# Square root and reciprocal in place of logarithm and exponential in the norms of a decoder, with a norm's squares and some products reordered

**Profiler page.** How to read it: one execution, slowest core, us unless ns; L and a number is a source line. 1 busy time by engine, 2 the same in 40 slices (tenths; PEclk the granted TensorE clock), 3 DMA queues, 4 the chain that set the end, 5 groups by cost and what they waited for, 6 DMA issues and landing times. The chain is left out here.

```text
span 4336.7 us, 40016 instructions
## 1 busy us (share of the span) xinstructions
PE 3493.1 (81%) x14699; PEld 1469.8 (34%) x14967; DVE 3340.8 (77%) x2930; ACT 1365.5 (31%) x2006; POOL 1277.1 (29%) x452
## 2 busy tenths in 40 slices
PE   5777759887899859887899858877899968974898
PEld 2222233333333333333333333323333333322444
DVE  5998469777899668778899758868799858867444
ACT  4666333124322233224322233213422143121101
POOL 1544204331344203342244303343244312332000
PEclk9888879898899979989799978989799978976899
DMA  4888302121122302222122201122122301210232
GB/s 154 303 319 315 148 22 81 68 83 54 66 73 73 119 16 73 68 82 69 58 74 73 110 32 66 67 82 78 44 73 73 124 32 59 73 58 15 73 102 75
DMA packets 72917, 393.38 MB, mean 91 GB/s; under 512 B 8080, under 2 KB 8208, under 8 KB 70288
## 3 DMA queue, kind: packets, MB, share of 16 engines
q1 hardware_dynamic: 69264, 384.44, 25.5%
q10 hardware_dynamic: 3456, 6.29, 0.4%
HBM read 320.45 MB, written 70.25 MB: 90 GB/s over the span
## 5 line engine op out<-in xcount | busy, mean ns | idle before, releaser
L261 PE MATMUL ps<-r,ring 128*128 128x512 bf16 (+2 forms) x1989 | 781.4, 393 | 45.1 <-POOL r L244 22.5
L1025 POOL TENSOR_TENSOR hh<-hh,bc 128x2048 f32<-128x2048 f32 x72 | 337.2, 4683 | 1070.9 <-DVE hh L950 1070.9
L258 PE MATMUL ps<-r,ring 128*128 128x512 bf16 (+1 forms) x1349 | 540.4, 401 | 107.6 <-DVE xc L990 38.4
L258 PE MATMUL ps<-xr,ring 128*128 128x512 bf16 x1536 | 607.4, 395 | 11.5 <-DMA ring<-wsplit 8.8
L262 PE MATMUL ps<-xr,ring 128*128 128x512 bf16 x1533 | 604.2, 394 | 2.6
L262 PE MATMUL ps<-r,ring 128*128 128x512 bf16 (+2 forms) x1355 | 542.5, 401 | 2.0
L910 ACT ACTIVATE da<-ps,params_sb 128x511 f32<-128x511 f32 x768 | 463.2, 691 | 72.1 <-PE ps L816 33.6
L1025 POOL TENSOR_TENSOR bc<-bc 128x2048 f32<-128x2048 f32 x64 | 299.5, 4679 | 375.6 <-DVE bc L950 375.6
L1025 POOL TENSOR_TENSOR r<-r,bc 128x2048 f32<-128x2048 f32 x56 | 263.2, 4701 | 327.3 <-DVE r L950 327.3
L950 DVE TENSOR_TENSOR_SCAN hh<-da,hh 128x2048 f32<-128x2048 f32 x72 | 330.5, 4590 | 1.5
L917 ACT ACTIVATE row<-ps 128x512 f32<-128x512 f32 x100 | 59.7, 597 | 764.7 <-PE ps L262 764.7
(11 more groups left out here) (241 smaller groups left out, 6367.4 us busy)
## 6 DMA issues: line engine op xcount, KB each, us to landing
ring<-wsplit SPq DMA_DIRECT2D x304, 768.0 KB, 4.3
r<-wstream SPq DMA_DIRECT2D x76, 768.0 KB, 7.4
wsplit<-ring SPq DMA_DIRECT2D x58, 768.0 KB, 4.5
wsplit<-r SPq DMA_DIRECT2D x18, 768.0 KB, 5.7
r<-xT SPq DMA_DIRECT2D x7, 1024.0 KB, 4.8
r<-gates_dram SPq DMA_DIRECT2D x3, 2048.0 KB, 8.4
bc<-guwT SPq DMA_DIRECT2D x4, 1024.0 KB, 7.1
out<-xr SPq DMA_DIRECT2D x4, 1024.0 KB, 3.9
```

What stands on the lines that cost most here:

```text
L258: mm = pe.matmul(out, w_hi, x_hi, start=start, stop=False)
L261: pe.matmul(out, w_hi, x_lo, start=False, stop=False)
L1025: pool.tensor_tensor(quartet(s), quartet(s), k.out_rows, ALU.mult).then_inc(read, 1)
```

**Timings so far.**

| | before |
|---|---|
| time, median of 3 runs | 4341.19 us (4337.18 to 4343.31) |
| profiled execution: its time, its span | 4338.52 us, 4336.7 us |
| busy: TensorE (PE) | 3493.1 us, 81% |
| busy: VectorE (DVE) | 3340.8 us, 77% |
| busy: ScalarE (ACT) | 1365.5 us, 31% |
| busy: GpSimd (POOL) | 1277.1 us, 29% |
| mean granted TensorE clock | 0.893 |

**Computes.**

```python
def _layernorm(x, axis=-1, eps=1e-05):
    m = jnp.mean(x, axis=axis, keepdims=True)
    v = jnp.var(x, axis=axis, keepdims=True)
    return (x - m) / jnp.sqrt(v + eps)
...
# inside the second layer's mixer: o is (tokens, 32 groups, 16)
mean = o.mean(-1, keepdims=True)
var = o.var(-1, keepdims=True)
on = (o - mean) * jax.lax.rsqrt(var + EPS) * gn_w + gn_b
o = on * (gh * jax.nn.sigmoid(gh))
...
x = _layernorm(x + _L0_attn_ref(x, ...))            # ln0, a selective scan
x = _layernorm(x + _L0_xattn_ref(x, side, ctx))     # ln1, two quantized products
x = _layernorm(x + _L0_ffn_ref(x, ...))             # ln2
x = _layernorm(x + _L1_attn_ref(x, ...))            # ln3, a gated recurrence with the group norm
x = _layernorm(x + _L1_xattn_ref(ctx, x, ...))      # ln4, a selective scan gated by silu(x)
x = _layernorm(x + _L1_ffn_ref(x, ...))             # ln5, a mixture of experts
```

**Patch.** In every norm the factor is the square root on ScalarE followed by VectorE's reciprocal, in place of the logarithm followed by an exponential with scale -0.5, both on ScalarE. The preloaded table is the square root's. In `close_batch` ln3's squares and roots are issued before and after the second to last silu of the next sequence, and two more of the products of the next sequence stand ahead of ln3's variances.

```diff
@@ -644,7 +644,7 @@
             s.silu(act, 1)
             tap(3)
             if norm:
-                norm.factors(act)
+                norm.roots(act)
             s.silu(act, 2)
             s.silu(act, 3)
             if here:
@@ -1031,8 +1031,8 @@
     def __init__(self, k, tag, parts, residual, mean_bank, var_bank, shared=False):
         self.shared = shared
         self.k, self.parts, self.residual, self.mean_bank, self.var_bank = k, parts, residual, mean_bank, var_bank
-        self.res, self.mean, self.cent, self.sq, self.var, self.ln, self.rs, self.out = [
-            k.sem(f"{tag}_{n}") for n in ("res", "mean", "cent", "sq", "var", "ln", "rs", "out")]
+        self.res, self.mean, self.cent, self.sq, self.var, self.root, self.rs, self.out = [
+            k.sem(f"{tag}_{n}") for n in ("res", "mean", "cent", "sq", "var", "root", "rs", "out")]
         self.factor = [k.row[:, h * HT:(h + 1) * HT] for h in range(2)]
 
     def half(self, region, h, pair):
@@ -1067,16 +1067,13 @@
                 act.wait_ge(self.cent, 2 * h + pair + 1)
                 act.activation(self.half(k.xr, h, pair), self.half(k.xc, h, pair), ACT.Square).then_inc(self.sq, 1)
 
-    def factors(self, act):
+    def roots(self, act):
         k = self.k
         act.wait_ge(self.sq, 4)
-        act.preload_act_table(ACT.Ln)
+        act.preload_act_table(ACT.Sqrt)
         for h in range(2):
             act.wait_ge(self.var, h + 1)
-            act.activation(self.factor[h], self.var_bank[h], ACT.Ln, bias=k.eps[:, 0:1]).then_inc(self.ln, 1)
-        for h in range(2):
-            act.wait_ge(self.ln, h + 1)
-            act.activation(self.factor[h], self.factor[h], ACT.Exp, scale=-0.5).then_inc(self.rs, 1)
+            act.activation(self.factor[h], self.var_bank[h], ACT.Sqrt, bias=k.eps[:, 0:1]).then_inc(self.root, 1)
 
     def sums(self, dve):
         for h in range(2):
@@ -1095,6 +1092,8 @@
     def scaled(self, dve):
         k = self.k
         for h in range(2):
+            dve.wait_ge(self.root, h + 1)
+            dve.reciprocal(self.factor[h], self.factor[h]).then_inc(self.rs, 1)
             dve.wait_ge(self.rs, h + 1)
             for pair in range(2):
                 dve.tensor_tensor(self.half(k.xr, h, pair), self.half(k.xc, h, pair), self.over(self.factor[h]),
@@ -1618,8 +1617,8 @@
     with ExitStack() as ctx:
         def sem(name):
             return k.sem(f"close_{name}")
-        mean, cent, sq, var, ln, rs, gat, nrm, out, gsplit, scaled = [
-            sem(n) for n in ("mean", "cent", "sq", "var", "ln", "rs", "gat", "nrm", "out", "gsplit", "scaled")]
+        mean, cent, sq, var, root, rs, gat, nrm, out, gsplit, scaled = [
+            sem(n) for n in ("mean", "cent", "sq", "var", "root", "rs", "gat", "nrm", "out", "gsplit", "scaled")]
         mixed, turned, zg, yz = [sem(n) for n in ("mixed", "turned", "zg", "yz")]
         logits, st, ex, exd, sgd, gates, rows_mm, rows_in, gmm, *gcopy = [
             sem(n) for n in ("logits", "st", "ex", "exd", "sgd", "gates", "rows_mm", "rows_in", "gmm", "gcopy_act", "gcopy_dve")]
@@ -1672,10 +1671,11 @@
                     s.low_product(pe, j)
             after_mixer.means(pe)
             if ahead:
-                s.low_product(pe, 2)
+                for j in range(2, 5):
+                    s.low_product(pe, j)
             after_mixer.variances(pe)
             if ahead:
-                for j in range(3, 7):
+                for j in range(5, 7):
                     s.low_product(pe, j)
             pe.wait_ge(after_mixer.out, 4)
             for c in range(4):
@@ -1738,19 +1738,19 @@
             for c in range(KM):
                 act.wait_ge(cent, c + 1)
                 act.activation(k.xc[:, c, :], o[:, c, :], ACT.Square).then_inc(sq, 1)
-            act.preload_act_table(ACT.Ln)
+            act.preload_act_table(ACT.Sqrt)
             act.wait_ge(var, 1)
-            act.activation(k.row[:], k.ps[:, 5, :], ACT.Ln, bias=k.eps[:, 0:1]).then_inc(ln, 1)
-            act.wait_ge(ln, 1)
-            act.activation(k.row[:], k.row[:], ACT.Exp, scale=-0.5).then_inc(rs, 1)
+            act.activation(k.row[:], k.ps[:, 5, :], ACT.Sqrt, bias=k.eps[:, 0:1]).then_inc(root, 1)
             if ahead:
                 s.silu(act, 2)
                 for j in range(3, J0):
                     s.first_tap(act, j)
-                    if j >= 4:
+                    if 4 <= j < J0 - 1:
                         s.silu(act, j - 1)
             after_mixer.squares(act)
-            after_mixer.factors(act)
+            if ahead:
+                s.silu(act, J0 - 2)
+            after_mixer.roots(act)
             if ahead:
                 s.silu(act, J0 - 1)
             for c in range(4):
@@ -1764,7 +1764,7 @@
             if ahead:
                 s.magnitude(act, 2)
                 s.magnitude(act, 3)
-            after_states.factors(act)
+            after_states.roots(act)
             if ahead:
                 s.exponential(act, 0)
             act.wait_ge(ex, 1)
@@ -1824,6 +1824,8 @@
                 dve.tensor_tensor(o[:, c, :], o[:, c, :], k.gg[:, c, :], ALU.mult).then_inc(gat, 1)
             if ahead:
                 s.other_taps(dve, 2)
+            dve.wait_ge(root, 1)
+            dve.reciprocal(k.row[:], k.row[:]).then_inc(rs, 1)
             dve.wait_ge(rs, 1)
             for c in range(KM + 1):
                 if c < KM:
```

**Outcome.** Slower: a run takes 0.81% more time than it did.

The changed kernel is slower: 4375.7 us, median of 4 runs (4368.03 to 4379.94), against 4339.18 us before (4 runs, 4336.85 to 4343.31). The ratio is 1.0081, 95% interval 1.0062 to 1.0100, or some 35 us. The predicted time was 4364 us.

The account below looks back on a forecast made before the run. Where nothing hides it, the serial chain from PE's variance through ScalarE's factor to VectorE's scaling was taken as the bound. Terms 19 + 5 + 11 - 6 - 6 = +23 us gave 4364 us, 8 times in 10 between 4346 and 4380.

Parts of the forecast that it names:

- The price of a reciprocal: On VectorE: about 6.2 ns an element, from narrow reciprocals, thus 1.7 us for 256 elements and 3.3 us for 512.
- the rival: On VectorE: wide reciprocals stream at 0.45 us per half, about 2.5 us off each norm, 4305 us; chance of faster 0.06.
- The separate norms: Norms outside the fused blocks: reciprocals in series with the scaling; with the final one, some 19 us over the batches.
- The last norm: Final norm of the run: root, two reciprocals and four multiplies take 6.5 us against 5.1, +1.4 us.
- ln0: Separate layer norm with VectorE busy on range reductions first: +2.2 us.
- ln1: Separate layer norm: about +0.8 us if the square root's table is already there.
- The group norm's sum: Group norm, 512 elements of reciprocal: +1.2 us each, 5 us in all.
- ln4: Scaling had no idle time before it: both reciprocals add 3.3 us in three batches, 1.4 in the last, +11 us.
- The gain in ln3: Earlier squares and products moved forward end it 2.4 us sooner in three batches; +1.4 in the last, -6 us.
- ln5: In the fused preparation: without exponential and load the silu behind it comes 2 us sooner, three times, -6 us.

**Why the prediction was right in its direction and came out 12 us low.**

The main cause is the wide reciprocal on VectorE, in series with the scaling that waits for it. With every reciprocal cut to one column (the values then scaled by the root of a constant), and all roots and table loads left in place, the kernel took 0.9905 of the time before (4298.38 us against 4341.88 us) instead of 1.0081: the reciprocals cost about 76 us, and what the rest of the change saves, about 41 us together, does not pay for them. The rest is the square root in place of logarithm, exponential and a load, and the moves: ln3's squares ahead of a silu, and two more products ahead of ln3's variances. With the moves alone, logarithm and exponential left as they were, the kernel took 0.9984 of the time before, 7 us less; whether they are worth the same beside the square root no run shows.

1. The price of a reciprocal was extrapolated from 128x2 and 128x8 (166 and 203 ns) to 1.7 us for 256 columns and 3.3 us for 512. It measured 1747 and 3353 ns. A multiply of 128x512 takes 0.68 us. The step held, and with it the rival fell that wide reciprocals stream at 0.45 us per half. That rival's own sum was wrong too: 2.5 us off each of 24 norms is 60 us, or 4281 us, and not 4305.

   The Trainium skill's page "VectorE: DVE Perf Modes" (section "First, the fixed hardware budget") says that a reciprocal is run as an iterated divide with a repeat count of 8. The trace agrees in so far as the 128x512 reciprocal takes 4.9 times as long as the multiply of that shape; no run here shows the count.

2. The separate norms were to lose 1.4 us each, because the two halves no longer overlap: the exponentials of both halves were done early on ScalarE, while the second reciprocal stands between the first scaling and the second on VectorE. The last norm grew by 1.48 us (from 12.87 to 14.34 us, first add to last multiply). The terms written down for it add up to 6.4 us and not to the 6.5 given, so they make +1.3; from first root to last multiply it measured 6.57. ln0 was to lose 2.2 us, as range reductions hold VectorE until after the root is ready, and lost 2.0 to 3.3.

3. For ln1 the prediction took only 0.8 us, if the square root's table was still there from the step before. That condition failed: the load in front of the root stands 24 times in the trace after, once in every layer norm, as before. In ln1 the last load before it had been the square root's own, for the quantized product (second sequence, ScalarE):

```profile
1608.38 1.28 ACT L1234 ACT_TABLE_LOAD   x1 [3.31 <-PEq L1150]
...
1638.51 1.28 ACT L1073 ACT_TABLE_LOAD   x1
```

ln1 lost 1.48, 1.48, -0.21 and 1.47 us. The one that gained has another reason: TensorE's 16 products for the mean took 3.72 us there in place of 5.41, at a granted clock of 1.00 over the stretch around them, where that of the second sequence shows 0.84. With the moves undone that ln1 lost 1.49 us as well.

4. The group norm's sum (+5 predicted, +5.0 measured) came out by luck: 1.2 us were expected in each sequence, and it grew by 0.68, 0.64, 2.26 and 1.45. With the moves undone the third grew by 0.60 only, and all four by 3.3. ln4 (+11 predicted, +12.2 measured) was sized right for its reason. In ln4 the root is ready while VectorE still copies rows, so the sooner root buys nothing and both reciprocals add in full: 3.57 us each time in the first three sequences, against 3.3 predicted.

5. The gain in ln3 was right at its end and missed what lies behind. ln3 was to end 2.4 us sooner in three sequences and did so by 2.3 to 2.5, and the moves make nearly all of it: with them undone only 0.3 us were left. But the products that were moved ahead had kept TensorE busy up to the transposes behind ln3. After the change it idles 2.58 us there, and then the 16 transposes take 3.44 us in place of 1.91, at a mean granted clock of 0.56, that is nearly all at the lower level of 1.2 GHz. So the stretch from ln3 to ln4 grew by 0.74 to 0.94 us in each of the three sequences. With the moves alone it grew by 0.94, and that much of the 2.74 gained was gone again before ln4 began. With the reciprocals cut to one column, where the scaling ends sooner, the same order of products leaves no pause in these sequences, and the transposes take 1.91 us.

6. Of the terms in the sum the one that missed by most is ln5 where it lies in the next sequence's scan preparation, predicted at -2 us three times, since the silu behind it no longer waits for an exponential and its load. The mechanism is there: the silu starts 1.79 us after the second root, against 3.82 us after the second logarithm before. Yet from the start of ln5 to the first add of the next ln0 the kernel changed by -2.0, +2.0 and -1.8 us, -1.8 in sum instead of -6. In the second of these the products at the end of the preparation ran at a mean granted clock of 0.65 (after) against 0.87 (before), and that took back twice the gain (first before, then after; the clock is the first figure behind the five busy times and counts):

```profile
2519.00:2531.90 12.90, 11.20 (x37) 3.93 (x36) 1.72 (x2) 4.45 (x8) 0.00 (x0) 0.87 0.01 1
...
2538.00:2551.20 13.20, 12.51 (x33) 4.11 (x32) 0.00 (x0) 2.77 (x5) 0.00 (x0) 0.65 0.00 0
```

That loss does not come every time: with the moves undone, square root and reciprocals as in the change, the same stretch got 1.5, 1.2 and 1.6 us shorter. The gain is thus real and a little below the 2 us.

7. The larger part of the miss had no term in the prediction at all: it lies between the norms. In the two traces the norms that were priced one by one cost 32.7 us against some 29 predicted, and ln5 in the preparation gave back 1.8 in place of 6. That leaves some 10.6 of the 41.5 us, where the sum (+23) had nothing; most of it stands in three places.

   - From ln0 to ln1 each sequence took 0.65 to 1.48 us longer, 3.7 in sum. It comes with the square root, not with the moves, and only in part with the reciprocals' width: it was 3.5 us with the moves undone, 2.5 with the reciprocals cut to one column, and 0.0 with the moves alone. Why it comes stays open; in the second sequence VectorE starts 0.62 us after the end of ln0 in place of 0.33, and two products take 0.63 and 0.49 us in place of 0.38.
   - From ln3 to ln4 it was 2.4 us, the slow transposes of step 5.
   - From ln4 to ln5 it was 4.9 us, 3.6 of them in the first sequence. There a row of products near the end of the experts ran at a granted clock of 0.51 instead of 1.00, 628 ns for one in place of 387, and 2.5 us were lost around it.

   How much of the last the change brings every time, and how much is scatter, stays open: the trace after is that of an execution 4.2 us above its median, the four runs after spread over 12 us, and the four before over 6.5.

The table loads were the part of the change that worked. They fell from 113 to 93, 20 fewer at 1.283 us each, and ScalarE was busy 42.1 us less. Two of the loads that moved behind a norm cost little. In `mix_inputs` the tanh's load sits at the start of its block, 11 us ahead of the first tanh. In ln4 the next exponential has its load ahead of it now, and still starts 2.16 us after the first root, against 2.78 us after the first logarithm before.

The Trainium skill's page "ScalarE: Activation LUTs" (section "Table sets: the hidden batching unit") says that a logarithm followed by an exponential needs one load, as one set holds both. This trace differs: before, each of the 24 layer norms loaded once ahead of the logarithm and again between logarithm and exponential, 1283 ns each time. The measurement decides: it is that second load which the change drops, 24 times in the layer norms and 4 times in the group norm.

**What to carry to other kernels.**

Price a replaced operation on the engine that receives it, at its full width, and ask whether that engine also runs the next step: work that moves from an engine with time to spare onto the consumer can be paid for nearly in full (here 76 us for 89 us of reciprocals), even where it removes a longer chain elsewhere. Two narrow instances of an operation in the trace give its price per element, which held here at 32 and 64 times their width. When independent work is moved forward to fill one wait, look at the wait it used to fill.

**What the runs showed of the hardware.**

- A table load written ahead of a root was made again although the square root's table had been the last one loaded: four times, in ln1 of every sequence, 1283 ns each.
- TensorE's clock could turn a small pause into a second cost: 16 transposes took 1.91 us at a granted clock of 1.00 (2.4 GHz), where products ran right up to them, and 3.63 us at 0.53 (near 1.2 GHz) after 2.16 us without work. Not every pause did: in the last sequence with the reciprocals cut to one column they took 1.97 us at 1.00 after 3.31 us without work.
